# Attention scores: the mask written into the score bank by ScalarE instead of a TensorE matmul

### Which function is being tuned?

```python
q = rope(rms_norm(x @ Wq.T)) * Dh ** -0.5
k = rope(rms_norm(x @ Wk.T));  v = x @ Wv.T
scores = einsum('bhgtd,bhkd->bhgtk', q, k)
dist = arange(T)[:, None] - arange(T)[None, :]
scores = where((dist >= 0) & (dist <= 64), scores, finfo(float32).min)
out = einsum('bhgtk,bhkd->bhgtd', softmax(scores), v) @ Wo.T
```

### Which lines change?

TensorE's mask matmul stays for the first unit alone. For every later unit ScalarE copies the bfloat16 mask into the score bank, with one activation of 128 x 512 elements (function Copy), right after the four exponentials of the unit before. It first waits for its own semaphore `exped`, then counts up a new one, `masked`; TensorE's score matmuls wait for `masked` in place of `exped`, and add on what stands in the bank. No copy is made behind the last unit.

```diff
--- before.py
+++ after.py
@@ -61,6 +61,7 @@
         self.j, self.b, self.g, self.par = j, b, g, par
         self.tile = j * B + b
         self.n = j * (B * HKV) + (b * HKV + g)
+        self.m = (b * HKV + g) // 2
 
 
 class Tile:
@@ -552,8 +553,8 @@
         scored, maxed, exped, recip, normed, p_turn, p_hi, p_lo = (
             sem(s) for s in ("scored", "maxed", "exped", "recip", "normed", "p_turn", "p_hi", "p_lo"))
         down_done, fo_done, g0_done, table_set = (sem(s) for s in ("down_done", "fo_done", "g0_done", "table_set"))
-        ctx_done, c_hi, c_lo, out_done, gated, zeroed = (
-            sem(s) for s in ("ctx_done", "c_hi", "c_lo", "out_done", "gated", "zeroed"))
+        ctx_done, c_hi, c_lo, out_done, gated, zeroed, masked = (
+            sem(s) for s in ("ctx_done", "c_hi", "c_lo", "out_done", "gated", "zeroed", "masked"))
 
         def unit(j, l, lag, part):
 
@@ -651,13 +652,12 @@
                             e.wait_ge(k_lo, u.tile + 1)
                             if not (isinstance(u.j, int) and u.j == 0):
                                 e.wait_ge(k_window[u.b], u.j * 16)
-                        if not (isinstance(u.n, int) and u.n == 0):
-                            e.wait_ge(exped, u.n)
-
-                        at = (u.j + (TPB - 1)) // TPB * (2 * P)
-                        e.matmul(score_b[:, :].rearrange("p (w r c) -> p w r c", w=2, r=2), k.identb[:, :],
-                                 k.mask[:, bass.ds(at, 2 * P)].rearrange("p (w c) -> p w c", w=2).unsqueeze(2).broadcast_to([P, 2, 2, P]),
-                                 start=True, stop=False, skip_group_check=True)
+                        if isinstance(u.n, int) and u.n == 0:
+                            e.matmul(score_b[:, :].rearrange("p (w r c) -> p w r c", w=2, r=2), k.identb[:, :],
+                                     k.mask[:, 0:2 * P].rearrange("p (w c) -> p w c", w=2).unsqueeze(2).broadcast_to([P, 2, 2, P]),
+                                     start=True, stop=False, skip_group_check=True)
+                        else:
+                            e.wait_ge(masked, u.n)
                         for w in range(2):
                             for r in range(2):
                                 for i, (qs, ks) in enumerate(PASSES):
@@ -732,6 +732,12 @@
 
             @block.scalar
             def _(s):
+                def mask(at):
+
+                    nc.scalar.activation(score_b[:, :].rearrange("p (w r c) -> p w r c", w=2, r=2),
+                                         k.mask[:, bass.ds(at, 2 * P)].rearrange("p (w c) -> p w c", w=2).unsqueeze(2).broadcast_to([P, 2, 2, P]),
+                                         ACT.Copy).then_inc(masked, 1)
+
                 def steps(j, l, part):
                     u = unit(j, l, CTX, part)
                     if u:
@@ -770,6 +776,15 @@
                             ex = nc.scalar.activation(pr[:, u.g, i, :], score_b[:, i * P:(i + 1) * P], ACT.Exp,
                                                       bias=nmax[:, u.g, i:i + 1], accum_out=den[:, u.g, i:i + 1])
                         ex.then_inc(exped, 1)
+                        if u.m * 2 + u.par == UNITS - 1:
+                            if part != "last":
+                                s.wait_ge(table_set, 2)
+                                s.wait_ge(exped, u.n + 1)
+                                mask(2 * P)
+                        else:
+                            s.wait_ge(table_set, 2)
+                            s.wait_ge(exped, u.n + 1)
+                            mask((u.j + (TPB - 1)) // TPB * (2 * P))
                     t = own(j, l, 0, part)
                     if t:
```

### What does the profiler show before the change?

One profiled execution on the slowest core, in us unless ns is written; L12 is line 12 of the kernel. 1 busy time (PEld: TensorE's weight loads), 2 busy tenths in 40 slices (PEclk: granted clock), 3 DMA queues, 4 the chain that ended last, 5 costly groups with the idle time before them and its releaser, 6 DMA issues. The chain is left out here.

```text
span 664.9 us, 13749 instructions
## 1 busy us (share of the span) xinstructions
PE 589.6 (89%) x4376; PEld 405.9 (61%) x4376; DVE 543.0 (82%) x984; ACT 415.0 (62%) x1547; POOL 467.2 (70%) x432
## 2 busy tenths in 40 slices
PE   3869899778999999999999999999998787887893
PEld 1335656546777777777776777777777544554561
DVE  5885554567888888988888888888897599999997
ACT  3423344566787777777777787787777364555542
POOL 2998200779788888888888888888886256575750
PEclk9989999999999999999999999999999999989896
DMA  8899700011001001001001001100000000000001
GB/s 299 180 166 128 96 0 1 0 26 25 10 17 25 8 16 24 8 16 24 8 16 24 8 16 24 23 6 18 16 0 17 3 7 1 1 32 0 33 1 63
DMA packets 26600, 22.97 MB, mean 35 GB/s; under 512 B 16336, under 2 KB 21712, under 8 KB 26448
## 3 DMA queue, kind: packets, MB, share of 16 engines
q1 hardware_dynamic: 23696, 14.27, 8.3%
q0 software_dynamic: 2880, 8.39, 8.2%
HBM read 22.92 MB, written 2.10 MB: 38 GB/s over the span
## 5 line engine op out<-in xcount | busy, mean ns | idle before, releaser
L952 POOL TENSOR_TENSOR pr<-pr,rden 128x512 f32<-128x512 f32 x64 | 66.7, 1042 | 51.8 <-DVE rden L860 51.8
L617 PE MATMUL outb<-wo,cT 128*128 128x256 f16 x768 | 94.5, 273 | 2.5 <-DVE cT L824 2.3
L757 ACT ACTIVATE sq<-proj 128x128 bf16<-128x128 f32 x256 | 67.4, 278 | 45.3 <-PE proj L602 45.3
L602 PE MATMUL proj<-wq,xnT 128*128 128x512 f16 x384 | 93.5, 379 | 0.6 <-PEq L274 0.6
L770 ACT ACTIVATE pr<-score_k,nmax 128x128 f32<-128x128 f32 x256 | 91.8, 392 | 3.0 <-DVE nmax L834 3.0
L617 PEld LDWEIGHTS outb<-wo,cT 128*128 128x128 f16 x768 | 73.9, 98 | 23.6 <-DVE cT L824 8.9
L941 POOL TENSOR_TENSOR m<-m,l1xn 128x512 f32<-128x512 f32 x64 | 81.4, 1271 | 1.9 <-DVE l1xn L813 1.9
L944 POOL TENSOR_TENSOR m<-m,ss 128x512 f32<-128x512 f32 x64 | 66.6, 1041 | 5.0
L750 ACT ACTIVATE qT<-turn_q 128x512 f16<-128x512 f32 x64 | 38.2, 597 | 43.5 <-PE turn_q L673 43.5
L942 POOL TENSOR_TENSOR ss<-ss,mhalf 128x4 f32<-128x4 f32 x64 | 65.2, 1019 | 0.0
L770 ACT ACTIVATION_READ_ACCUMULATOR pr<-score_k,nmax 128x1 f32 x256 | 59.4, 232 | 0.0
(11 more groups left out here) (160 smaller groups left out, 1449.0 us busy)
## 6 DMA issues: line engine op xcount, KB each, us to landing
vwin<-vown SPq DMA_DIRECT2D x32, 128.0 KB, 2.3
x_sb<-in_x SPq DMA_DIRECT2D x4, 512.0 KB, 8.6
wq<-in_wq POOLq DMA_DIRECT2D x4, 512.0 KB, 7.6
wo<-in_wo POOLq DMA_DIRECT2D x4, 512.0 KB, 10.4
wf<-in_wf POOLq DMA_DIRECT2D x4, 512.0 KB, 13.4
kT<-kT SPq DMA_DIRECT2D x14, 128.0 KB, 2.6
x<-x_sb SPq DMA_DIRECT2D x3, 512.0 KB, 2.9
gu_raw<-in_wgu SPq DMA_DIRECT2D x2, 704.0 KB, 6.4
```

The source lines that it names most:

```text
L602: mm = e.matmul(bk[:, :], k.xnT[:, xs, kd, tokens(u)], w[:, ws, kd, cols], start=(kd == 0 and i == 0), stop=(kd == KD - 1 and i == 2))
L617: mm = e.matmul(out_b[u.b][:, 0:D], cT[:, cs, h].rearrange("p w q -> p (w q)"), k.wo[:, ws, u.g * G + h, :], start=(u.g == 0 and h == 0 an ...
L757: r = nc.scalar.activation(sq[:, u.par, h], bk[:, h * DH:(h + 1) * DH], ACT.Square, accum_out=ss[:, u.g, h:h + 1])
L952: nc.gpsimd.tensor_tensor(pr[:, u.g], pr[:, u.g], rden[:, u.g].unsqueeze(2).broadcast_to([P, 4, P]), ALU.mult).then_inc(normed, 1)
```

### How long did it take before?

| | before |
|---|---|
| time, median of 3 runs | 664.89 us (663.8 to 666.37) |
| profiled execution | 666.71 us, span 664.9 us |
| units' mask matmuls, first and last start | 132.1 and 510.1 us |
| window 314 to 362 us, 48 us of the attention's loop: TensorE busy | 46.71 us |
| VectorE busy | 42.03 us |
| ScalarE busy | 36.80 us |
| GpSimd busy | 41.93 us |
| granted TensorE clock there | 1.00 |

### Did it help?

The kernel now needs 5.0% more time.

| | before | after |
|---|---|---|
| time, median | 664.50 us (4 runs) | 697.75 us (4 runs) |
| ratio, 95% interval | | 1.0499 [1.0455, 1.0542] |
| span of the profiled execution | 664.9 us | 698.6 us |
| first and last score matmul of the 64 units | 132.5 and 511.0 us | 131.7 and 544.9 us |
| 314 to 362 us of the loop: TensorE busy | 46.71 us | 43.11 us |

The change makes the kernel slower by 5%, 33 us. From the first to the last score matmul the attention takes 413.2 us in place of 378.5 us, 34.7 us more, so all of the loss lies there.

The account below looks back on a forecast made before the run. The prediction took TensorE, 46.71 of 48 us busy, as fullest but tied into a ring with ScalarE's exponentials. A tile gains 2 x 0.21 and loses 2 x 0.5 us, over 15 tiles 8 us slower: 673 us, between 657 and 687.

Parts of the forecast that it names:

- copy's load on ScalarE: Attention loop: ScalarE can bear the added copy, 0.60 us each, as throughput, since it idles 43.5 us in 64 steps.
- ring: scores wait for the copy: Two steps in four: first score matmul moves from about 0.37 to about 0.85 us behind the exponentials, 0.5 us lost each.
- mask matmul saved: TensorE, two steps in four where the copy fits: 0.21 us gained each by dropping the mask matmul.
- ScalarE's room: ScalarE's idle time before the copy of q, 43.5 us in 64 steps, 0.68 us each, can take the copy.
- Direction: Whole kernel: slower, a tile by net 0.56 us; chance of slower by over 0.5% 0.67.
- the ring: Attention loop: a unit's scores, ScalarE's exponentials, then the one score bank is free for the next unit; the copy lies inside.
- The gain on TensorE: Attention loop: 0.21 us saved per unit without the mask matmul, 13 us over 63 units if TensorE alone set the pace.
- The opposite case, 655 us: Loose ring: sq and exponentials move forward, most of 13 us kept, about 655 us; faster by over 0.5% had chance 0.2.

### Why was the prediction wrong?

**What the change cost.** The kernel went from 664.5 to 697.75 us because ScalarE's copy came to lie in two chains at once. About 15 us (17 by the ratio of the runs) come from its place in ScalarE's order, shown by a run in which ScalarE made the copy into spare SBUF and nobody waited for it: 681.46 us, beside 666.2 us for the kernel before. About 20 us more come from TensorE's wait for the copy, shown by the same kernel with the copy in the score bank and TensorE waiting for it, its mask matmul kept: 701.57 us. Taking the mask matmul away then gives back some 4 us by the two ratios to the kernel before (1.0556 to 1.0499, intervals that overlap). Each run differs from the next by one part of the change, so these three are a split of the loss and not a second proof of its size.

The scores of successive units come in steps of about 6 us, four to a tile. Step 1 opens with ScalarE's squares of the tile's keys, step 2 holds the turned keys, steps 3 and 4 hold an extra projection on TensorE. The prediction's sum for a tile, and what the runs showed for each term:

| us a tile | forecast | measured | from |
|---|---|---|---|
| copy's load on ScalarE | 0 | 0.96 | copy into spare SBUF, against the kernel before |
| ring: scores wait for the copy | 1.0 | 1.24 | copy into the score bank with the mask matmul kept, against the copy into spare SBUF |
| mask matmul saved | -0.42 | -0.23 | kernel after, against the same with the mask matmul kept |
| sum | 0.56 as written (0.58 from its terms) | 1.98 | kernel after, against the kernel before |

**ScalarE's room: the step that failed.** The prediction took ScalarE's idle time, 43.5 us before its copies of q, as the reason to put the copy's load on ScalarE at nothing, and priced only the wait of TensorE. That idle time comes later in the step, before the copy of q and before the squares of q. The place of the new copy is ahead of the squares of the tile's keys. VectorE waits for those squares, then rotates the keys, and has the row maxima behind that in its order; the next exponentials need the maxima. Before, the exponentials of step 1 started 0.04 us behind the end of the maxima, the same distance as in the kernel after, where they wait for them; so this second chain had no slack, and no wait is listed for it in the loop of the kernel before (170 to 500 us). With the copy ahead of it VectorE waited 1.61 us in place of 0.44 us in the profile after, and the exponentials 0.86 us for the maxima. Step 1 grew by 1.6 us, where 0.5 us was forecast: 0.98 us of it came with the copy alone, when nobody waited for it, and the rest when TensorE waited too. Put behind the keys' squares and the values, the same copy with nobody waiting cost 0.45% [0.15, 0.74]: so the idle time is there, but not at that place.

**Direction, and the ring: right, a little small.** The prediction said that the copy lies between one unit's exponentials and the next unit's scores, and that two steps of a tile have no room for it, at 0.5 us each. In step 2 it is so: the first score matmul moved from 0.36 to 0.99 us behind the exponentials, and the step from 6.03 to 6.70 us. The term was short by about 0.15 us in that step: the prediction let TensorE follow the copy by the 0.15 us that it had seen behind the exponentials, and it followed by 0.30 us (343.95 to 344.25 us). The copy is not the reason. With the mask matmul put back, that matmul followed the copy by 0.15 us; with neither matmul nor copy, the score matmul followed the exponentials by 0.26 us. The gap was read from one kind of matmul and used for another. The Trainium skill, Perfetto Trace Analysis, "Summary: the profiler window per engine type", says that a ScalarE row ends with the write's acknowledgement and leaves out the travel of the semaphore. The trace agrees in that a gap stands behind the row, 0.15 us at the least. As measured, ring and saved matmul alone make a tile 1.0 us longer, so the direction does not hang on the step that failed. One reading was too simple: at 350.04 us of the kernel before, ScalarE alone was said to hold TensorE, but TensorE had just waited 0.38 us for the low parts of the keys from VectorE, with the exponentials close behind.

**The gain on TensorE: too large.** The prediction priced the removed matmul at 0.21 us of TensorE's pace in the two steps in which the copy fits, 3 and 4; in the tile shown of the kernel after they win 0.14 and 0.16 us. Without the matmul and without any copy the kernel was 7.7 us faster, not the 13 us that 63 times 0.21 us give. Step 2 won 0.03 us, since it waits for VectorE's keys (0.38 us) whatever TensorE saves; steps 1, 3 and 4 won 0.14, 0.14 and 0.22 us. The 64 rows of that matmul are 24 us of busy time. The Trainium skill, Perfetto Trace Analysis, "Identifying the Most-Contended Engine", says that the busy share of matmuls is not a good measure of how near TensorE is to its limit, because pipelined instructions look smaller in the trace. The trace agrees that the busy share misleads; here the rows look longer than their pace and not smaller (0.38 us a row, 0.21 us from start to start), and the measurement decides.

**The opposite case, 655 us.** It needed exponentials that move forward as TensorE's projections come earlier, so that most of 13 us is kept. There was less to keep: with the matmul left out and no copy made at all, the kernel took 658.51 us. With the copy, the exponentials come later and not earlier, behind the row maxima in step 1, and the scores behind the copy in steps 1 and 2.

**What stays open.** No run put the copy into the score bank at the later place, behind the keys' squares, with TensorE waiting for it. So what the ring would cost there isn't known.

### What carries over to other kernels?

Ask of an added instruction not only whether its engine has idle time, but what stands behind it in that engine's order and whether that has slack: here 63 copies cost 15 us at one place and 2 to 3 us a few instructions later. Follow the chain over the next engine's queue as well, and look for values that arrive just in time (here the exponentials started 0.04 us behind the row maxima, and no wait was listed), since they become the next bound. When work moves from a full engine into a ring of waits, compare the two times between the same two events (exponentials' end to first score: 0.36 and 0.99 us), not the busy times.

### What did the hardware show?

- ScalarE's copy of 512 bfloat16 columns from SBUF into PSUM is a row of 0.60 us in the kernel after, and ScalarE's next instruction began 0.53 to 0.54 us behind its start.
- A mask matmul that waited for ScalarE started 0.15 us behind the end of ScalarE's row, behind an accumulator read (343.86 to 344.01 us before) and behind the copy (341.72 to 341.87 us, with the matmul put back) alike. A score matmul that waited started 0.26 to 0.30 us behind it: 0.26 and 0.30 us behind the copy in the kernel after (337.29 to 337.55 us, 343.95 to 344.25 us), 0.26 us behind an accumulator read without mask matmul and copy. No run shows the cause.
- ScalarE's squares of the keys took a mean of 0.27 us each with the copy ahead of them and 0.34 us with the copy behind them, as in the kernel before. In the first case VectorE stood waiting beside them. No run shows the cause.
